# Key-rotation scaling on GpSimd, output weights in three PSUM banks, four last pairs by column halves, and new instruction orders

## The diff under test

`key_rope_scaled`, the multiplication of the keys' rotated columns by their row scales, moves from VectorE to GpSimd. The products of the output weights use PSUM banks 0, 1 and 5 in place of 0 and 1. `LAST_Y` goes from 2 to 4: the last four pairs of heads, in place of two, are multiplied outside of `ps_y`, first for the left 256 columns and then for the right ones. The orders of DMA issues and of TensorE, ScalarE, VectorE and GpSimd work are new, as is the order of uses of every shared bank. The instructions that are executed are otherwise the same ones.

```diff
-LAST_Y = 2
+LAST_Y = 4
 BANK_USES = [
...
-    [("pv", 0), ("pv", 1), ("pv", 3), ("pv", 5), ("turn", 1), ("pv", 6), ("turn", 3), ("pv", 9), ("pv", 10), ("pv", 11),
-     ("turn", 4), ("pv", 14), ("pv", 16), ("pv", 17), ("turn", 7), ("pv", 18), ("pv", 19), ("pv", 21), ("pv", 22),
-     ("pv", 25), ("turn", 8), ("turn", 9), ("pv", 26), ("pv", 28), ("turn", 11), ("turn", 13), ("pv", 31), ("turn", 15)],
+    [("pv", 0), ("pv", 1), ("pv", 3), ("pv", 4), ("pv", 5), ("turn", 0), ("pv", 8), ("turn", 3), ("pv", 10), ("pv", 12),
+     ("turn", 5), ("pv", 14), ("pv", 15), ("turn", 6), ("turn", 7), ("o", 6), ("o", 8), ("pv", 20), ("o", 11),
+     ("pv", 22), ("pv", 25), ("o", 13), ("turn", 8), ("pv", 26), ("turn", 10), ("pv", 28), ("pv", 30), ("turn", 13),
+     ("turn", 15)],
...
     @block.sync
-        load_pack(7); load_wo(1); load_gate_tables(); load_gate_zeros(); load_gate_weights(); load_gate_mask(); load_wo(0)
-        load_wo(2); load_wo(3); load_wo(4); load_wo(5); load_wo(6); load_wo(7); store(0); store(1); stored()
+        load_pack(7); load_gate_zeros(); load_gate_weights(); load_wo(1); load_wo(0); load_gate_mask(); load_wo(2)
+        load_wo(3); load_wo(4); load_wo(5); load_wo(6); load_wo(7); load_gate_rows(); store(0); store(1); stored()
...
     @block.tensor
-        output_product(10); output_product(11); output_product(12); output_product(13); last_products(0); last_products(1)
+        output_product(10); output_product(11); last_products(0); last_products(1)
...
     @block.vector
-        def key_rope_scaled(half):
-            tiles = slice(4 * half, 4 * half + 4)
-            rope = k_rows[:, tiles, KL:HW]
-            dve.wait_ge(k_scale_ready, half + 1)
-            dve.wait_ge(key_turned, half + 1)
-            dve.tensor_tensor(rope, rope, by_row(0, tiles), ALU.mult).then_inc(k_rows_ready, 1)
...
     @block.gpsimd
+        def key_rope_scaled(half):
+            tiles = slice(4 * half, 4 * half + 4)
+            rope = k_rows[:, tiles, KL:HW]
+            pool.wait_ge(key_turned, half + 1)
+            pool.wait_ge(k_scale_ready, half + 1)
+            pool.tensor_tensor(rope, rope, by_row(0, tiles), ALU.mult).then_inc(k_rows_ready, 1)
...
-        constants(); rope_weights(0); key_rows_turned(0); rope_weights(1); rope_weights(2); query_rows(2); rope_weights(3)
-        rope_weights(4); value_parts(0); key_rows_turned(1); query_rows(4); rope_weights(5); rope_weights(6); value_parts(1)
+        constants(); rope_weights(0); rope_weights(1); rope_weights(2); key_rows_turned(0); key_rope_scaled(0)
+        query_rows(2); rope_weights(3); rope_weights(4); value_parts(0); key_rows_turned(1); key_rope_scaled(1)
```

More of the change, by code:

```diff
@@ L433, in stored @@
             sp.wait_ge(out_done, 32)
-        load_own(); load_key_weights(); load_x(0); load_x(1); load_x(2); load_query_weights(); load_own_tables(); load_x(3)
-        load_x(4); load_x(5); load_pack(0); load_key_rope(0); load_x(6); load_pack(1); load_pack(2); load_x(7)
-        load_key_rope(1); load_own_mask(); load_pack(3); load_pack(4); load_pack(5); load_pack(6); load_gate_rows()
-        load_pack(7); load_wo(1); load_gate_tables(); load_gate_zeros(); load_gate_weights(); load_gate_mask(); load_wo(0)
-        load_wo(2); load_wo(3); load_wo(4); load_wo(5); load_wo(6); load_wo(7); store(0); store(1); stored()
+        load_own(); load_key_weights(); load_x(0); load_x(1); load_x(2); load_query_weights(); load_x(3); load_own_tables()
+        load_x(4); load_x(5); load_x(6); load_pack(0); load_pack(1); load_pack(2); load_x(7); load_key_rope(0)
+        load_key_rope(1); load_pack(3); load_own_mask(); load_pack(4); load_pack(5); load_pack(6); load_gate_tables()
+        load_pack(7); load_gate_zeros(); load_gate_weights(); load_wo(1); load_wo(0); load_gate_mask(); load_wo(2)
+        load_wo(3); load_wo(4); load_wo(5); load_wo(6); load_wo(7); load_gate_rows(); store(0); store(1); stored()
     @block.tensor
@@ L643, in last_products @@
                 output_product(pair, last_y[half], half_columns(half))
[L645 to L673, removed]
+        warm_up(2, 4); key_weight_transposes(); row_transposes(0); own_transposes(); row_transposes(1); key_product(0)
@@ new lines, in _ @@
+        row_transposes(2); key_product(1); own_products(); row_transposes(3); key_product(2); row_transposes(4)
+        key_product(3); row_transposes(5); row_transposes(6); key_product(4); key_product(5); query_latent_transposes()
+        query_weights(0); key_product(6); query_weights(1); queries(0); query_weights(2); row_transposes(7); queries(1)
+        query_transposes(0); queries(2); query_transposes(1); key_transposes(0); key_product(7); query_weights(3); scores(0)
+        query_weights(4); query_transposes(2); scores(1); queries(3); scores(2); queries(4); query_transposes(3)
@@ new lines, in _ @@
+        prob_transposes(0); scores(3); prob_transposes(1); query_weights(5); query_weights(6); weighted_latents(0)
+        scores(4); prob_transposes(2); prob_transposes(3); weighted_latents(1); query_transposes(4); scores(5)
+        key_transposes(1); scores(6); weighted_latents(2); weighted_latents(3); prob_transposes(4); scores(7)
+        prob_transposes(5); scores(8); weighted_latents(4); queries(5); weighted_latents(5); prob_transposes(6); scores(9)
+        prob_transposes(7); queries(6); attended_transpose(0); attended_transpose(1); scores(10); prob_transposes(8)
@@ new lines, in _ @@
+        weighted_latents(6); query_transposes(5); scores(11); prob_transposes(9); weighted_latents(7); weighted_latents(8)
+        scores(12); prob_transposes(10); weighted_latents(9); query_weights(7); attended_transpose(2); attended_transpose(3)
+        scores(13); prob_transposes(11); query_transposes(6); scores(14); queries(7); prob_transposes(12)
+        weighted_latents(10); weighted_latents(11); scores(15); scores(16); query_transposes(7); prob_transposes(13)
+        scores(17); scores(18); weighted_latents(12); weighted_latents(13); prob_transposes(14); attended_transpose(4)
@@ new lines, in _ @@
+        attended_transpose(5); scores(19); prob_transposes(15); output_weights(0); weighted_latents(14); prob_transposes(16)
+        scores(20); weighted_latents(15); prob_transposes(17); scores(21); attended_transpose(6); scores(22)
+        prob_transposes(18); weighted_latents(16); weighted_latents(17); output_weights(1); prob_transposes(19); scores(23)
+        attended_transpose(7); output_weights(2); prob_transposes(20); scores(24); scores(25); prob_transposes(21)
+        output_weights(3); weighted_latents(18); scores(26); scores(27); scores(28); prob_transposes(22); output_weights(4)
@@ new lines, in _ @@
+        weighted_latents(19); weighted_latents(20); scores(29); prob_transposes(23); output_weights(5); weighted_latents(21)
+        prob_transposes(24); scores(30); scores(31); prob_transposes(25); weighted_latents(22); weighted_latents(23)
+        weighted_latents(24); weighted_latents(25); prob_transposes(26); output_weights(6); output_weights(7)
+        prob_transposes(27); attended_transpose(8); gate_product(); prob_transposes(28); attended_transpose(9)
+        prob_transposes(29); weighted_latents(26); weighted_latents(27); prob_transposes(30); attended_transpose(10)
@@ L674, in _ @@
+        attended_transpose(11); output_product(0); output_product(1); prob_transposes(31); weighted_latents(28)
+        weighted_latents(29); weighted_latents(30); output_product(2); attended_transpose(12); output_product(3)
+        attended_transpose(13); output_product(4); weighted_latents(31); output_product(5); attended_transpose(14)
         attended_transpose(15); output_product(6); output_product(7); output_product(8); output_product(9)
-        output_product(10); output_product(11); output_product(12); output_product(13); last_products(0); last_products(1)
+        output_product(10); output_product(11); last_products(0); last_products(1)
@@ L827, in gate_taken @@
             act.activation(gate[:, :], gate[:, :], ACT.Silu).then_inc(gate_ready, 1)
[L829 to L832, removed]
@@ L838, in _ @@
[L838 to L841, removed]
-        attended_rows(7); attended_rows(8); prob_parts(9); attended_columns(2); attended_columns(3); softmax_exp(11)
@@ L858, in _ @@
-        output_weights_taken(15); softmax_exp(29); attended_columns(9); prob_parts(27); softmax_exp(30); softmax_exp(31)
-        prob_parts(28); attended_rows(26); attended_rows(27); attended_rows(28); prob_parts(29); attended_columns(10)
-        attended_columns(11); prob_parts(30); attended_rows(29); attended_columns(12); attended_columns(13); prob_parts(31)
-        attended_rows(30); attended_rows(31); attended_columns(14); attended_columns(15); gate_taken()
+        root_loaded(); own_deviations(); key_weights_taken(); rows_taken(0); own_taken(); rows_taken(1); rows_taken(2)
@@ new lines, in _ @@
```

(80 more changed lines are left out.)

43 lines of the change are left out of this document (removed), and 17 rows, old and new, of the table BANK_USES.

## The computation

```python
xn = layernorm(x)                                         # x: 1024 x 512
q = rms_norm(xn @ wq_a.T, q_norm_w) @ wq_b.T              # 192 latents, 32 heads of 128 + 64
kv = xn @ wkv_a.T                                         # 64 latents and 64 rotated columns
k_pe = rope(kv[..., 64:])
kv_up = rms_norm(kv[..., :64], kv_norm_w) @ wkv_b.T       # 32 heads: k_nope 128, v 128
scores = (q_nope . k_nope + rope(q_pe) . k_pe) / sqrt(192)
probs = softmax(causal(scores))
s = concat(probs @ v) @ wo.T                              # 4096 -> 512
W = (W_q - zeros) * scales * scale2 * mask                # 512 x 512, groups of 16
out = x + s * silu(xn @ W.T + bias)
```

## Where the time went without the edit

| | |
|---|---|
| time, median of 3 runs (lowest to highest) | 141.59 us (140.68 to 142.21) |
| the profiled execution: time / span of its slowest core | 139.63 us / 137.8 us |
| TensorE matmul busy (share of the span) | 131.3 us (95%) |
| VectorE, ScalarE, GpSimd busy | 100.9, 102.7, 43.3 us |
| chain that ended last: TensorE, ScalarE, VectorE, DMA | 75%, 8%, 6%, 5% |
| mean granted TensorE clock of this core | 0.996 |

### Profiler output for the unedited kernel

The page is one execution under the profiler, slowest core; times in us unless marked ns, Lnnn a source line. Parts: engine busy times, 40 slices in busy tenths (PEclk is TensorE's granted clock), DMA queues, the critical chain, the costliest instruction groups (busy, mean ns, idle before and its releaser), DMA issues.

```text
span 137.8 us, 3504 instructions; the slowest of 8 cores (137.1 to 137.8 us)
## 1 busy us (share of the span) xinstructions
PE 131.3 (95%) x1272; PEld 101.7 (74%) x1272; DVE 100.9 (73%) x272; ACT 102.7 (74%) x260; POOL 43.3 (31%) x59
## 2 busy tenths in 40 slices
PE   5999999999999999999999999999999999999980
PEld 1589987687788789898898685595559544988870
DVE  0702989889999998798999859889878396563053
ACT  4053964889999889998779989898998659754500
POOL 4000097278990706021000008930890030300000
PEclk9999999999999999999999999999999999999998
DMA  3899999972409999999300081787999600000002
GB/s 95 241 273 335 336 327 314 226 248 52 184 5 264 271 316 295 335 328 333 152 10 0 13 275 58 177 286 235 292 256 265 213 0 0 0 0 5 0 0 78
DMA packets 5489, 24.44 MB, mean 177 GB/s; under 512 B 608, under 2 KB 1376, under 8 KB 3936
## 3 DMA queue, kind: packets, MB, share of 16 engines
q1 hardware_dynamic: 5472, 24.22, 57.4%
HBM read 23.95 MB, written 0.26 MB: 176 GB/s over the span
## 4 chain that ended last, share of the span: by engine, by line
PE 75%; ACT 8%; DVE 6%; DMA 5%; issue 3%; POOL 0%; POOLq 0%; DVEq 0%; ACTq 0%
PE ps_t L556 10%; PE ps_long L585 6%; DMA wo_raw<-wo_t 5%; PE ps_gap L496 5%; PE ps_y L496 4%; PE ps_long L445 4%; PE ps_long L447 4%; PE ps_long L446 4%; PE ps_t L613 3%; PE ps_gap L503 2%; PE ps_y L445 2%; PE ps_y L447 2%; PE ps_y L446 2%; PE ps_t L616 1%; PE ps_short L445 1%
## 5 line engine op out<-in xcount | busy, mean ns | idle before, releaser
L917 DVE TENSOR_TENSOR pt_lo_long<-ps_t,pt_hi_long 128x512 f16<-128x512 f32 (+3 forms) x32 | 17.4, 585 | 2.7 <-ACT pt_hi_long L752 2.5
L902 DVE CUSTOM_DVE_ANT_0 sm_long<-ps_long,causal 128x1024 f32<-128x1024 f32 (+3 forms) x16 | 16.3, 1021 | 2.0 <-PE ps_long L447 1.8
L741 ACT ACTIVATE p_long<-sm_long,row_min 128x1024 f32<-128x1024 f32 (+3 forms) x16 | 16.0, 1001 | 1.0 <-DVE row_min L902 1.0
L752 ACT CAST pt_hi_long<-ps_t 128x512 f16<-128x512 f32 (+3 forms) x32 | 14.6, 512 | 1.1 <-PE ps_t L556 0.9
L556 PE MATMUL ps_t<-ident,p_long 128*128 128x128 f32 x104 | 14.2, 275 | 0.0
L1103 POOL TENSOR_TENSOR b_lo<-pack,b_hi 128x256 fp32r<-128x256 f32 x8 | 5.9, 741 | 25.6 <-ACT b_hi L717 25.3
L1124 POOL TENSOR_TENSOR x_t<-x_t,gate_zero 128x512 f32<-128x512 f32 x4 | 5.1, 1285 | 26.5 <-ACT x_t L767 26.5
L556 PEld LDWEIGHTS ps_t<-ident,p_long 128*128 128x128 f32 x104 | 11.6, 140 | 2.1 <-issue 1.6
L445 PE MATMUL ps_long<-k_hi,q_hi 128*128 128x512 f32 (+2 forms) x32 | 12.3, 384 | 0.1
L447 PE MATMUL ps_long<-k_hi,q_lo 128*128 128x512 f32 (+2 forms) x32 | 11.2, 352 | 0.0
L446 PE MATMUL ps_long<-k_lo,q_hi 128*128 128x512 f32 (+2 forms) x32 | 11.2, 351 | 0.0
(11 more groups left out here) (317 smaller groups left out, 396.8 us busy)
## 6 DMA issues: line engine op xcount, KB each, us to landing
wo_raw<-wo_t SPq DMA_DIRECT2D x8, 1152.0 KB, 6.9
pack<-q_pack SPq DMA_DIRECT2D x8, 768.0 KB, 7.3
wo_raw<-x SPq DMA_DIRECT2D x8, 256.0 KB, 7.7
gate_scale<-w_scale SPq DMA_DIRECT2D x1, 1024.0 KB, 13.6
gate_zero<-w_zero SPq DMA_DIRECT2D x1, 1024.0 KB, 16.5
x_t<-w_int SPq DMA_DIRECT2D x1, 1024.0 KB, 18.8
x_t<-w_mask SPq DMA_DIRECT2D x1, 1024.0 KB, 22.1
rope_k<-gate_rows SPq DMA_DIRECT2D x1, 512.0 KB, 4.6
```

The lines of the kernel that those rows point to most:

```text
L741: act.activation(probs[:, 0:width], masked[:, 0:width], ACT.Exp, scale=-1.0, bias=row_min[:, u:u + 1], accum_out=row_sum[:, u:u + 1]).then ...
L752: act.copy(hi[:, c * BANK:c * BANK + width], ps_t[k % 2][:, 0:width]).then_inc(pt_hi, 1)
L902: dve.tensor_tensor_reduce(masked[:, 0:width], ps[:, start:start + width], causal[:, S - width:S], -SCALE, -MASKED, ALU.add, ALU.min, row_ ...
L917: dve.tensor_tensor(lo[:, cols], ps_t[k % 2][:, 0:width], hi[:, cols], ALU.subtract).then_inc(pt_done, 1)
```

## Measured

New time over old: 0.9957, so close to no change.

The kernel after the change takes 139.89 us (median of 22 runs, 139.29 to 155.25), the kernel before 140.31 us beside it (22 runs). The ratio is 0.9957 with a 95% interval of 0.9941 to 0.9974: 0.6 us faster, a clear difference but a small one.

A forecast was written before the change was run, and what follows sets the result against it. TensorE was taken as the bound, its matmuls filling 131.25 of 137.80 us. From 141.59 us, 0.9 for the end and 0.2 for the orders were taken off, giving 140.5 us, range 138.8 to 142.3.

The forecast's parts named there:

- The end: After the last matmul: with four pairs by halves VectorE ends near 134.8 in place of 135.7, 0.9 us earlier.
- The orders and the third bank: Middle of the kernel: new orders and a third bank for output weights give 0.2 us, some stalls going, others coming.
- The bound of 1.1 us on what the orders can win: Middle of the kernel: only some 1.1 us of visible TensorE waits remain, the most that orders and bank win back.
- what is hidden in modelled matmul times: TensorE: a possible further gain inside modelled matmul times, beyond the 1.1 us of visible waits; no size given.
- The strongest way to a slower kernel: New order starves TensorE at a few places, 2.5 us together, time 143.2 us; chance 0.15 of slower by over 1%.
- The move of the key scaling: Two 0.42 us operations leave VectorE, two of about 0.74 us join GpSimd; neither engine is the limit, gain nothing.

## Review

### Why the prediction was right about the end and wrong about the orders

The change made the kernel 0.6 us faster (ratio 0.9957, 0.9941 to 0.9974). The main cause is the end: with four pairs of heads instead of two multiplied by halves of the columns, the gated sum over the full width is done while TensorE still works, and VectorE has only the second half's two operations left behind the last matmul. That stretch fell from 2.1 to 1.2 us on all eight cores, and this part alone gave a ratio of 0.9944 (0.9916 to 0.9973). All the rest of the change together gave 1.0021 (0.9994 to 1.0048).

- **The end, 0.9 us less: right.** The forecast had the gated sum start 1.4 us earlier against the last matmul and only 0.46 and 0.43 us of VectorE behind it. Measured on the slowest core: the gated sum starts 2.46 us ahead of the last matmul in place of 1.03, the second half takes 0.46 us from 134.74 to the next start at 135.20, then 0.42, and it is 0.9 us less in all.
- **The orders and the third bank, 0.2 us less: the step that failed.** Measured alone with the move to GpSimd, they cost 0.3 us (0.21% of 141); the interval goes from 0.1 us gained to 0.7 us lost. Under that small number lie large ones, in the profiled executions: four of eight cores reach the gate product 1.0 us earlier, every core takes 0.7 us more from there to the last matmul (0.1 us of both is one transpose that changed sides), and two of eight cores stood 1.1 and 1.2 us at the last load of output weights.
- **The bound of 1.1 us on what the orders can win: no bound.** The forecast took it from the time without a matmul in the middle of the kernel. Four cores came to the gate product 1.0 us earlier in spite of two new visible waits ahead of it (0.8 to 0.9 us for the key rows, up to 0.7 for the own rows). If these waits count at their full length, some 2 us were won where the matmul records of the kernel before show about 1 us of idle time. The forecast did name what is hidden in modelled matmul times, and gave it nothing. The Trainium skill, Perfetto Trace Analysis, section Identifying the Most-Contended Engine, says that the matmul busy share is no good measure of how close a kernel is to its limit, since pipelined instructions look smaller in the trace. The trace fits that: on core 1 matmul busy went from 130.56 to 129.75 us, 0.8 us less, while these larger shifts took place.
- **The strongest way to a slower kernel, TensorE starved at a few places: it came true in part.** One place was named, the key rows behind GpSimd's work, and TensorE waits 0.9 us there. The place that decides in the profile was not: the last load of output weights. With that load cut to a quarter the changed kernel took 139.56 us, ratio 0.9901 (0.9871 to 0.9931) instead of 0.9957 (only the ratios compare: the kernel before took 141.06 us beside this run and 140.31 beside the change); the same cut in the kernel before gave 0.9994 (0.9957 to 1.003). So most of this cost, some 0.8 us, came with the change. It is not that TensorE comes too early: it reaches the load 7.1 us after its issue in both kernels. The load lands later, after 7.2 us in the mean of the eight cores in place of 6.5, and after 8.1 and 8.2 on the two that end last. The change had put the 512 KB load of the gate's rows right behind it; with only that load moved ahead of six of the weight loads, the mean landing was 6.7 us and the ratio 0.9919 (0.9889 to 0.9950). That interval touches the one of the whole change, so the later landing is explained better than the time is. The forecast read the DMA order of the diff and did not ask what now shares the engines with the last load that TensorE needs.
- **The move of the key scaling, nothing: missed.** With the scaling put back on VectorE, in the one place tried, the ratio was 1.0002 (0.9980 to 1.0024), and TensorE waited 1.31 instead of 0.88 us for the key rows. VectorE's 0.42 us for it, taken from other operations of the same shape, was right only where GpSimd was not in the way: in the kernel before the first scaling took 0.41 and 0.42 us on two cores and 0.73 to 0.95 us on the other six, the second 0.65 to 0.67.
- **The time, 140.5 us: near.** 139.89 us was measured, and the range (138.8 to 142.3) held it. The sum went out from 141.59 us, a median of three runs; the kernel before has 140.31 over 22, so the start point was 1.3 us high and the forecast gain of 1.1 us was 0.5 too large. The two errors cancel in part, and that the time came so near is partly luck. The gain itself came from the end alone, as the rest, forecast to give 0.2 us, gave nothing.

Not tried: the third bank for output weights apart from the orders, since the order of bank uses and the order of products are made for each other. Nor is it shown by a run what the 0.7 us behind the gate product are; 0.1 us is the transpose that changed sides, and the chain of waits shows 0.6 us of cast and rest of one block in a row there, of which only the part that TensorE had no other work for counts.

### What to carry to other kernels

Where the last step on another engine is longer than the products that hide it, leave more of the last products for after the point where that step can begin: it costs no work and is read exactly from the timeline of the last 5 us. On several cores, look at all of them and not at the slowest: here, in one execution, six gained up to 1.3 us and two lost, and one late load made most of the difference. One execution can mislead too, so compare the fastest, the median and the slowest core over all runs. When instruction orders are made anew, the order of DMA issues is part of them: ask of each load that a saturated engine waits for what else is in flight beside it. Compare a load's time from issue to landing over all cores, since it differed here by up to 3 us between the cores of one execution.

### What the runs showed of the hardware that was not expected

- Some VectorE operations stand until GpSimd's operation is nearly done. In the kernel before, the first scaling of 128x256 with both inputs in SBUF took 0.42 us on core 3 and 0.41 on core 7, where it started 0.08 and 0.09 us ahead of the end of a GpSimd operation. On the other six cores it started 0.46 to 0.67 us ahead of that end and took 0.73 to 0.95 us, and on all six it ended 0.27 or 0.28 us after GpSimd's operation. That fits an operation that waits and then runs its 0.42 us, and not one that runs slower throughout. The scaling of the same shape with one input in PSUM took 0.42 us beside GpSimd's work. A 128x128 product of the row tables took 0.62 us in the kernel before, beside GpSimd's work, and ended 0.09 us after it; after the change, when GpSimd stood still, it took 0.29 us. In the timeline, core 0 of the kernel before, then core 3 of it, then core 0 of the kernel after:

```profile
18.76 0.67 POOL L1138 TENSOR_TENSOR rot_a<-p_long,rope_k 128x256 f32<-128x256 f32 x1
18.90 0.62 DVE L1007 TENSOR_SCALAR row_tables<-rows_own,own_rms 128x128 f32<-128x128 f32 x1
...
21.21 0.74 POOL L1103 TENSOR_TENSOR b_lo<-pack,b_hi 128x256 fp32r<-128x256 f32 x1
21.48 0.75 DVE L1030 TENSOR_TENSOR sm_long<-sm_long,k_scale 128x256 f32<-128x256 f32 x1
```

```profile
20.64 0.73 POOL L1103 TENSOR_TENSOR b_lo<-pack,b_hi 128x256 fp32r<-128x256 f32 x1 [0.16 <-ACT b_hi L717]
...
21.29 0.42 DVE L1030 TENSOR_TENSOR sm_long<-sm_long,k_scale 128x256 f32<-128x256 f32 x1
```

```profile
17.32 0.29 DVE L1008 TENSOR_SCALAR row_tables<-rows_own,own_rms 128x128 f32<-128x128 f32 x1
```

  The Trainium skill, GPSIMD Engine Reference, section Specifications, says that GpSimd shares its SBUF interfaces with VectorE, and names VectorE instructions with two SBUF inputs or in a 2-port mode as the ones in contention. The trace agrees for the scaling, which has two SBUF inputs (0.73 to 0.95 us against 0.42); in which mode the product of the row tables runs no trace shows.
- A load seems to be slowed by one that is issued behind it on the same queue. The last 1152 KB took 7.2 us in the mean of the eight cores with 512 KB issued right behind them (6.9 to 7.0 in three more kernels with that order), and 6.7 us with the 512 KB moved ahead (6.5 in the kernel before, which also has them ahead). This is one execution of each kernel, and the cores of one execution differ more than that, from 5.0 to 7.7 us and from 5.3 to 8.2.
